# The second router of a two-layer gated block: logits from the raw x and a centred gate, one search of all tiles, and low halves on GpSimd

**Trace summary.** How to read it: one execution, slowest core, us unless ns; L and a number is a source line. 1 busy time by engine, 2 the same in 40 slices (tenths; PEclk the granted TensorE clock), 3 DMA queues, 4 the chain that set the end, 5 groups by cost and what they waited for, 6 DMA issues and landing times.

```text
span 672.6 us, 20757 instructions
## 1 busy us (share of the span) xinstructions
PE 650.3 (97%) x7436; PEld 565.4 (84%) x7436; DVE 428.0 (64%) x996; ACT 452.6 (67%) x1149; POOL 300.3 (45%) x220
## 2 busy tenths in 40 slices
PE   8999998999899999999999999999999999999994
PEld 5557676888899999988999898758999999999994
DVE  6699666578797666565644459886975444444442
ACT  3567878454798877777756478727986665566661
POOL 1004436447156545545563313312565555555542
PEclk9689999999999999999999999889999999999998
DMA  8809203180798577998967299755654454544532
GB/s 288 316 18 301 59 28 98 23 310 28 257 270 179 109 176 188 210 255 198 210 129 109 35 355 385 265 196 131 132 80 81 74 81 79 72 84 72 77 54 31
DMA packets 106713, 101.64 MB, mean 151 GB/s; under 512 B 53019, under 2 KB 92069, under 8 KB 105718
## 3 DMA queue, kind: packets, MB, share of 16 engines
q1 hardware_dynamic: 91110, 79.21, 39.8%
q0 software_dynamic: 14976, 20.58, 19.7%
q10 hardware_dynamic: 528, 0.52, 0.2%
HBM read 62.74 MB, written 26.26 MB: 132 GB/s over the span
## 4 chain that ended last, share of the span: by engine, by line
PE 85%; DVE 5%; POOL 4%; ACT 2%; issue 2%; DMA 1%; SPq 1%; POOLq 0%; DVEq 0%; ACTq 0%
PE bank L1334 10%; PE bank L1336 10%; PE bank L1335 10%; PE bank L1347 10%; PE bank L1348 10%; PE bank L1349 10%; PE bank L1457 2%; POOL weights L863 2%; PE bank L1034 2%; PE bank L979 1%; PE bank L1036 1%; PE bank L1035 1%; PE bank L1217 1%; PE bank L1198 1%; PE bank L1115 1%
## 5 line engine op out<-in xcount | busy, mean ns | idle before, releaser
L1710 ACT ACTIVATE work<-bank,b_cols 128x128 f32<-128x128 f32 x624 | 178.5, 385 | 129.4 <-PE bank L1336 129.0
L1334 PE MATMUL bank<-x_arena,weights 128*128 128x128 f16 x1248 | 213.1, 219 | 1.6 <-issue 1.5
L1335 PE MATMUL bank<-x_arena,weights 128*128 128x128 f16 x1248 | 213.1, 219 | 0.0
L1336 PE MATMUL bank<-x_arena,weights 128*128 128x128 f16 x1248 | 213.1, 219 | 0.0
L2206 DVE TENSOR_TENSOR work<-work 128x512 f16<-128x512 f32 x156 | 100.9, 688 | 148.1 <-ACT work L1718 144.3
L1347 PE MATMUL bank<-weights,work 128*128 x624 | 170.2, 273 | 1.4 <-issue 1.1
L1349 PE MATMUL bank<-weights,work 128*128 x624 | 170.1, 273 | 0.0
L1348 PE MATMUL bank<-weights,work 128*128 x624 | 170.1, 273 | 0.0
L1334 PEld LDWEIGHTS bank<-x_arena,weights 128*128 x1248 | 122.1, 98 | 2.8 <-issue 1.8
L1335 PEld LDWEIGHTS bank<-x_arena,weights 128*128 x1248 | 122.1, 98 | 0.8
L1336 PEld LDWEIGHTS bank<-x_arena,weights 128*128 x1248 | 122.1, 98 | 0.0
(11 more groups left out here) (246 smaller groups left out, 1074.7 us busy)
## 6 DMA issues: line engine op xcount, KB each, us to landing
weights<-in_L_ffn_W SPq DMA_DIRECT2D x76, 256.0 KB, 6.4
raw<-in_L_ffn_W SPq DMA_DIRECT2D x44, 256.0 KB, 3.9
split_dram<-row_arena SPq DMA_DIRECT2D x12, 512.0 KB, 5.8
weights<-split_dram SPq DMA_DIRECT2D x3, 2048.0 KB, 16.3
token_rows<-row_arena SPq DMA_DIRECT2D x1, 2072.0 KB, 7.8
weights<-in_L_ffn_sW SPq DMA_DIRECT2D x8, 256.0 KB, 6.9
x_sum<-x_arena SPq DMA_DIRECT2D x4, 512.0 KB, 4.1
x_arena<-in_L_ffn_b SPq DMA_DIRECT2D x2, 1024.0 KB, 6.8
```

Source lines behind the costliest of these rows:

```text
L1334: nc.tensor.matmul(o, w1_at[f][c][0].block(), hi, start=c == 0, stop=False)
L1335: nc.tensor.matmul(o, w1_at[f][c][0].block(), lo, start=False, stop=False)
L1336: m = nc.tensor.matmul(o, w1_at[f][c][1].block(), hi, start=False, stop=c == DC - 1)
L1710: m = nc.scalar.activation(hid[:, k, f * P:f * P + P], h_ps[k][half][:, g * P:g * P + P], ACT.Gelu, bias=b1_cols[n][:, f, bass.ds(e, 1)], ...
```

**Timings so far.**

- time, median of 3 runs: 672.0 us (670.63 to 672.53)
- profiled execution, span: 672.6 us (highest of the three times: 672.53)
- PE busy: 650.3 us, 97% of the span
- VectorE (DVE) busy: 428.0 us, 64%
- ScalarE (ACT) busy: 452.6 us, 67%
- GpSimd (POOL) busy: 300.3 us, 45%
- mean granted TensorE clock: 0.981
- chain that ended last: PE 85%; DVE 5%; POOL 4%; ACT 2%; issue 2%; DMA 1%

**Computes.**

```python
def _layernorm(x, axis=-1, eps=1e-05):
    m = jnp.mean(x, axis=axis, keepdims=True)
    v = jnp.var(x, axis=axis, keepdims=True)
    return (x - m) / jnp.sqrt(v + eps)

def _L1_ffn_ref(x, Wr, W1, b1, W2, b2):
    x_flat = x.reshape(-1, dim)
    logits = x_flat @ Wr
    w, ind = jax.lax.top_k(logits, K)          # K = 2 of E = 8
    w = jax.nn.softmax(w, axis=-1)
    combine = jnp.einsum('tke,tk->te', jax.nn.one_hot(ind, E, dtype=x.dtype), w)
...
x = x + jnp.tanh(g_xattn[1]) * _L1_xattn_ref(ctx_1024, _layernorm(x, axis=-1), ...)
x = x + jnp.tanh(g_ffn[1]) * _L1_ffn_ref(_layernorm(x, axis=-1), L1_ffn_Wr, L1_ffn_W1, L1_ffn_b1, L1_ffn_W2, L1_ffn_b2)
```

**Change tried.** The second router's logits are taken from transposes of x itself; the gate's columns are centred once (their mean over the 256 features taken off, during the first mixture), and the difference of the two best logits is multiplied by the reciprocal deviation of the token before it goes into the weight. The transposes wait for the update of x and no longer for the normalised tiles. The search runs once over 16 tiles. GpSimd makes the low halves of batches 0 to 2 behind its last reciprocal root. ScalarE's order is new, and so are the places and numbers of the clock-keeping products; TensorE counts rows ahead of the low halves of batch 3.

```diff
         vsum_ps = bank[7][:, 0:DC * B]
+        gate_sums_ps = bank[1][:, 0:E]
...
-            return bank[6][:, i * E:TT * E] if i < TT - TB else bank[2][:, (i - TT + TB) * E:TB * E]
+            return bank[6][:, i * E:TT * E]
...
             def store_rows(n, first, end):
-                sp.wait_ge(words_ready, n + 1 + first // (TT - TB))
+                sp.wait_ge(words_ready, n + 1)
...
             store_rows(1, TT - TB, TT)
+            sp.wait_ge(router_tp_done, 2 * B)
...
                 mid_roots(i, count + 1)
-                if i == norm1(2, B - 2):
-                    pool.wait_ge(shift_ready, B - 1)
-                    router_rows_low(0)
+            for b in range(B - 1):
+                router_rows_low(b)
             first_rows(1)
...
             keep_clock(bank[1], 2)
+            for c in range(DC):
+                m = nc.tensor.matmul(gate_sums_ps, minus_half[:, 0:1].broadcast_to([P, P]), gate_cols[:, 1, c, :], start=c == 0, stop=c == DC - 1)
+            m.then_inc(gate_sums_done, 1)
             project(B - 1)
...
-                if h == 0 and b:
-                    keep_clock(tp_ps[0], 2)
-                if (b, h) == (B - 1, 1):
-                    pe.wait_ge(last_half, 1)
-                else:
-                    pe.wait_ge(router_ln_done, half_no(b, h))
+                pe.wait_ge(x_updated, TT + TB * b + 2 * h + 2)
                 for c in range(DC):
                     for t in range(2):
-                        m = nc.tensor.transpose(half_ps(h)[:, c, t * P:t * P + P], router_xln[b][:, 2 * h + t, c * P:c * P + P], ident)
+                        m = nc.tensor.transpose(half_ps(h)[:, c, t * P:t * P + P], x_sb[:, TB * b + 2 * h + t, c * P:c * P + P], ident)
                 m.then_inc(router_tp_done, 1)
 
             def router_logits1(b, h):
-                if (b, h) == (0, 0):
-                    keep_clock(bank[7], 3)
+                keep_clock(bank[7], 1)
                 pe.wait_ge(router_xlnT_ready, half_no(b, h))
...
-                        if t % 2 == 0 and c == DC - 1:
-                            keep_clock(bank[7], 1)
                 m.then_inc(xlnT_used, 1)
-                keep_clock(bank[7], 1)
...
+            for h in range(2):
+                router_turn1(0, h)
             for b in range(B):
                 for h in range(2):
-                    router_turn1(b, h)
-                for h in range(2):
                     router_logits1(b, h)
+                    if b < B - 1:
+                        router_turn1(b + 1, h)
...
+            keep_clock(bank[7], 10)
+            router_counts(1, 0, TT)
             rows_low(B - 1)
-            router_counts(1, 0, TT - TB)
-            keep_clock(bank[6], 3)
-            router_counts(1, TT - TB, TT)
-            keep_clock(bank[6], 24)
+            keep_clock(bank[6], 20)
             row_table(1)
...
-            for b in range(B):
-                halves(norm_router, b)
-                if b == 0:
-                    halves(attended_squares, 3)
-                    nc.scalar.activation(minus_ident, ident, ACT.Copy, scale=-1.0)
-                if b == 2:
-                    router_high(b)
-                halves(router_read_out, b)
-                if b != 2:
-                    router_high(b)
-            weights_of_experts(1, 0, TT - TB)
+            halves(norm_router, 0)
+            halves(attended_squares, 3)
+            nc.scalar.activation(minus_ident, ident, ACT.Copy, scale=-1.0)
+            halves(router_read_out, 0)
+            router_high(0)
+            halves(router_read_out, 1)
+            norm_router(1, 0)
+            halves(router_read_out, 2)
+            norm_router(1, 1)
+            halves(router_read_out, 3)
+            router_high(1)
+            halves(norm_router, 2)
+            router_high(2)
+            norm_router(3, 0)
+            router_high(3)
             nc.scalar.activation(rows_wide, row16[:, :].unsqueeze(2).broadcast_to([P, P, TT]), ACT.Copy)
             nc.scalar.activation(tiles_wide, cst("tile")[:, 0:ROUTED + 1].unsqueeze(2).broadcast_to([P, ROUTED + 1, TT]), ACT.Copy)
             nc.scalar.activation(token16, cst("token"), ACT.Copy)
-            weights_of_experts(1, TT - TB, TT)
+            weights_of_experts(1, 0, TT)
...
+            def centred_gate():
+
+                dve.wait_ge(gate_sums_done, 1)
+                V.scalar_tensor_tensor(gate_cols[:, 1, :, :], gate_sums_ps.unsqueeze(1).broadcast_to([P, DC, E]), 1.0 / P, gate_cols[:, 1, :, :], ALU.mult, ALU.add)
...
-                V.tensor_tensor(top[0][:, g], top[0][:, g], top[1][:, g], ALU.subtract).then_inc(diff_ready, 1)
+                if n:
+                    link(V.tensor_tensor(top[0][:, g], top[0][:, g], top[1][:, g], ALU.subtract))
+                    V.tensor_tensor(top[0][:, g], top[0][:, g], mid_rstd[:, 2 * B:3 * B, :].rearrange("p b t -> p (b t)"), ALU.mult).then_inc(diff_ready, 1)
+                else:
+                    V.tensor_tensor(top[0][:, g], top[0][:, g], top[1][:, g], ALU.subtract).then_inc(diff_ready, 1)
...
             place_rows(0)
+            centred_gate()
             tile_experts(0)
...
-            def router_low(b):
-
-                dve.wait_ge(rows_hi, B + b + 1)
-                hi = rows_out[:, TB * b:TB * b + TB, 0:D]
-                V.tensor_tensor(rows_out[:, TB * b:TB * b + TB, D:2 * D], router_xln[b], hi, ALU.subtract).then_inc(rows_lo, 1)
...
             last_norm()
-            router_low(1)
-            router_low(2)
-            pick_experts(1, 0, TT - TB)
-            pick_experts(1, TT - TB, TT)
-            row_words_of(1, 0, TT - TB)
-            row_words_of(1, TT - TB, TT)
+            pick_experts(1, 0, TT)
+            row_words_of(1, 0, TT)
             place_rows(1)
```

More of the change, by code:

```diff
@@ L382, in build @@
         turn_taken = sem("turn_taken")
+        gate_sums_done = sem("gate_sums_done")
         half_picked, weight_picked = per_layer("half_picked"), per_layer("weight_picked")
@@ L1145, in router_counts @@
             def router_counts(n, first, end):
-                pe.wait_ge(picked_ready, n + 1 + first // (TT - TB))
+                pe.wait_ge(picked_ready, n + 1)
                 counts = counts_ps[n]
@@ L1682, in weights_of_experts @@
             def weights_of_experts(n, first, end):
-                act.wait_ge(diff_ready, n + 1 + first // (TT - TB))
+                act.wait_ge(diff_ready, n + 1)
                 nc.scalar.activation(gate_w[0][:, first:end], top[0][:, first:end], ACT.Tanh, scale=0.5 if n else 0.5 / W_SCALE).then_inc(sig_ready, 1)
@@ L2052, in pick_experts @@
                     V.tensor_copy(logits[:, g, :].rearrange("p t e -> p (t e)"), logits1_ps(first)[:, 0:m * E]).then_inc(logits_done, 1)
-                dve.wait_ge(logits_done, B + n * (1 + first // (TT - TB)))
+                dve.wait_ge(logits_done, B + n)
+                found = work[:, 2432:2560].rearrange("p (t e) -> p t e", t=TT) if n else r_a
                 rev = cst("rev").unsqueeze(1).broadcast_to([P, m, E])
@@ L2060, in pick_experts @@
                     link(V.reduce_max(top[k][:, g], logits[:, g, :], AX))
-                    link(V.tensor_tensor(r_a[:, g, :], logits[:, g, :], per_token(top[k][:, g]), ALU.is_equal))
-                    link(V.tensor_tensor(r_a[:, g, :], r_a[:, g, :], rev, ALU.mult))
-                    link(V.reduce_max(order[k][:, g], r_a[:, g, :], AX))
+                    link(V.tensor_tensor(found[:, g, :], logits[:, g, :], per_token(top[k][:, g]), ALU.is_equal))
+                    link(V.tensor_tensor(found[:, g, :], found[:, g, :], rev, ALU.mult))
+                    link(V.reduce_max(order[k][:, g], found[:, g, :], AX))
                     link(V.tensor_tensor(pick[k][:, g, :], rev, per_token(order[k][:, g]), ALU.is_equal))
@@ L2159, in row_words_of @@
                 part = slice(first, end)
-                dve.wait_ge(sig_ready, n + 1 + first // (TT - TB))
+                dve.wait_ge(sig_ready, n + 1)
                 dve.wait_ge(rows_hi, B * (n + 1))
```

**Outcome.** New time over old: 1.0093, so slower.

The change makes the kernel slower: 676.3 us (median; 672.7 to 681.8) against 670.6 us (666.7 to 672.5), a ratio of 1.0093 with a 95% interval of 1.0067 to 1.0119. Executions of both kernels scatter by many microseconds, part of it ahead of the second router. The profiled execution of before was among the longest of its kernel (span 672.6), that of after among the shortest of its own (670.7), so spans are not compared here.

The account below looks back on a forecast made before the run. It took a relay, not one engine, to bound the stage: VectorE's search and row words, placement, TensorE's table, gather, second FFN. From 672.0, placement about 4 us earlier less 1 us for TensorE gave 668.9 us, range 667.3 to 672.4.

Parts of the forecast that it names:

- 1 us given back on TensorE: Second router: 1 us taken off the gain because TensorE's counts, low halves and 20 products must end before the table.
- GpSimd's three subtractions: Low halves of batches 0 to 2, said to run beside ScalarE's work and be done by placement's start near 437.8.
- The single search: VectorE's search of 128 columns: twelve or so steps of about 0.32 us, ending near 434.5 instead of 440.9.
- ScalarE's weights: Behind all other ScalarE work, ready at 436.9; with 0.8 for row words, placement near 437.8, about 4 us earlier.
- the sum: ScalarE's work from 421.28: copies and read-outs 7.5, normalised tiles 5.2, wide rows 1.90, rest about 1; 15.6 us.
- the strongest case against it: TensorE stays at half clock: low halves about 2 us longer, 20 products 4.5 more, table over 2 us late; 674.2.
- a gap of 3.5 us: TensorE's expected idle time before the counts in the second router, some 3.5 us, after which half clock might stay.

**Why the prediction was wrong.**

The forecast was 668.9 us, 3.1 below the 672.0 that it counted from: placement (the VectorE steps that give each row its place) 4 us earlier, and 1 us given back on TensorE. Measured were 676.3 us against 670.6, a ratio of 1.0093 (1.0067 to 1.0119).

**The main cause is TensorE's clock.** Over all executions whose clock was listed, the mean granted clock was 0.9798 with the change (17 executions, 676.4 us on average) and 0.9882 without (63 executions, 670.6 us). Before, times fell by 5.4 us for each 0.01 of mean clock (a straight line through the 63), so 0.0084 less is about 4.5 us of the 5.9 us between these means. The line through the 17 executions with the change, 3.8 us for each 0.01, gives 3.2 us. Both are estimates, as a mean clock does not say where in the kernel the clock was lost; the remaining 1.3 to 2.7 us are there at equal clock. The runs show two places where the change loses the clock.

- *In the logits' phase.* The new order has 8 wide clock-keeping products there, where 25 stood; what is left is transposes and products of 8 columns. In one profiled execution with this order TensorE was granted 0.50 for 20 us there, with no gap in its records, and the logits came 7.8 us late. With two products for each half batch instead of one, none of 12 executions had a mean clock of 0.976 or less, where 13 of 53 had it with one (the changed kernel and three edits of it) and none of 75 with the old order; the ratio came down to 1.0041 (1.0007 to 1.0074). That none of the 12 had it could still be chance, about once in 30.
- *Ahead of the counts.* TensorE stands idle for 6.0 us until the search ends, and comes out at half clock. The counts, the low halves of the last batch and 20 products follow in order, and the table stands behind them: 7.3 and 8.9 us after placement in two profiles, against 5.5 where VectorE sets it. With 34 products in the gap the clock held in the profiled execution and the ratio was 1.0036 (1.0001 to 1.0071), or 1.006 between the means of all executions. With 4 products instead of the 20, the table was back at 5.5 us, and the ratio 1.0015 (0.9990 to 1.0041).

The steps that failed, one by one. Distances are counted from the start of VectorE's last add of beta, near the end of the update of x:

1. *GpSimd's three subtractions were to run beside VectorE at no cost.* They did not. Three VectorE steps took 2.01, 2.44 and 2.07 us, where they take 0.16, 0.73 and 0.29 with no subtraction running. With the low halves on VectorE behind the search, the search ended 3.9 us earlier and the ratio was 1.0015 (0.9977 to 1.0053), or 1.003 between the means of all executions. TensorE then stood idle for 0.41 us ahead of the counts instead of 6.0.
2. *The single search was to take twelve or so steps of 0.32 us, from when the last half batch is normalised.* The step was right (0.29, one every 0.32). The start was not: it was to come at 10.3 us and came at 13.7. Some 1.2 us of that are the logits, which were ready only at 11.5; the rest are the first two held steps, without which it came at 11.6. The third held step made the search itself 1.8 us longer.
3. *ScalarE's weights were to set the placement, 4 us earlier than before.* The weights waited 1.25 us for the search. ScalarE itself was ready 2 us later than the sum said: a read-out was taken at 0.54 us for a half batch, but one came every 1.50 us, and TensorE worked without a gap in between. Placement came 0.8 us earlier than in the first profile of the old order, which had lost its clock ahead of the last logits, and 0.6 later than in a second one (the old kernel with the centred gate alone), which had not.
4. *TensorE was to give back 1 us.* The table came 1.8 and 3.4 us later behind placement than where VectorE sets it; with the clock held by 34 products it was 0.6 us.
5. *The clock was to be an unlikely way out.* The prediction named half clock through the low halves and the 20 products as the strongest case against it, and gave 674.2 us, 2.2 above its start; measured was a loss of 5.7. The chance for slower was put at 0.08, with a gap of 3.5 us already in the sum. In all three profiles that have the idle stretch at 4.3 to 6.0 us the clock fell in it, so 0.08 was too low. The thinned-out logits' phase was not weighed at all.

What held: the second FFN was not changed (216.1 and 215.9 us from its first product to the end), except where the clock fell at its start (217.4).

The repairs were not tried together, and their intervals overlap, so the share of each loss is not settled beyond this; no repair was shown to be faster than the old kernel. Nor was it tried whether the transposes or the narrow products let the clock fall in the logits' phase. The Trainium skill, "TensorE: Matmul & The Clock Gate", section "Part 4: PE-mode transpose", says that transposes do not count as TensorE being busy in the way that products do. The full records at 0.50 agree with that, but do not show it, as the 8-column products ran in the same phase and four other profiles of this order ran it at 1.00.

**What to carry to other kernels.**

Work that moves to GpSimd need not be free for VectorE: look which VectorE steps will run in the same microseconds, and put the move where none on the path does. Products that only keep the clock are part of the schedule: when a phase gets shorter, count what is left in it, and do not put a fixed number of them on the path behind a wait. Where executions scatter, compare the mean granted clock over many of them before one profile is trusted, and take a second profile of the old kernel too: its first one here was slow in the very stretch that was compared.

**What the runs showed of the hardware.**

A GpSimd subtraction of 128x1024 (2.06 us) held a VectorE instruction of four elements a partition for its whole length (2.01 us, against 0.16 with no subtraction running). In the old profile this could be seen only faintly, because batch statistics ran beside the one subtraction there and were not held:

```profile
426.30 1.40 DVE L2332 BATCH_NORM_STATS2 ln_stats<-x_arena 128x6 f32<-128x256 f32 x4
426.42 2.06 POOL L858 TENSOR_TENSOR row_arena<-weights,row_arena 128x1024 f16<-128x1024 f32 x1 [0.47 <-DVE lg L2347]
427.74 0.38 DVE L2339 BATCH_NORM_AGGREGATE r_a<-ln_stats 128x2 f32<-128x6 f32 x4
428.15 0.36 DVE L2341 TENSOR_SCALAR lg<-r_a 128x4 f32<-128x4 f32 x1
```

Only the last step, 0.36 us where it takes 0.17 elsewhere, ends with the subtraction at 428.5. And a TensorE whose records show no gap can be granted half clock for 20 us (0.50 from about 417.6 to 438 in the profile with 4 products ahead of the table).
